# Both feed-forwards with scaling, rounding and transposing of x in one step, and a new order of pieces on each engine

## The diff under test

Scaling x (amax, scale, value, magnitude) and rounding and transposing it (round, xq, turn x, xqT) get the same lag, so every later piece has a lag smaller by one. Three steps instead of four are laid into the attention, and the steps on their own are 3 to 9 instead of 4 to 10, seven as before. FEED_ORDER is new for GpSimd, VectorE and ScalarE; TensorE's is unchanged. The functions of the pieces and the last tiles written by hand are unchanged.

```diff
-FILL_STEPS = 4
+FILL_STEPS = 3
...
-TURN_O, PROJ, SCALE_X, TURN_X, UP_, QUANT_H, TURN_H, DOWN, X2, STORE = range(10)
+TURN_O, PROJ, SCALE_X, UP_, QUANT_H, TURN_H, DOWN, X2, STORE = range(9)
+TURN_X = SCALE_X
 
 FEED_ORDER = {
-    "pool": (("xq", TURN_X), ("rstd", PROJ), ("xb", TURN_O), ("hq", QUANT_H)),
-    "dve": (("on", TURN_O), ("x2", X2), ("h", QUANT_H), ("x round", TURN_X), ("x1", PROJ), ("h scale", QUANT_H),
-            ("var", PROJ), ("h rinv", QUANT_H), ("x amax", SCALE_X), ("h value", QUANT_H), ("x scale", SCALE_X),
-            ("shift", PROJ), ("x value", SCALE_X), ("h round", QUANT_H)),
-    "act": (("silu", UP_), ("onT", TURN_O), ("h mag", QUANT_H), ("xn", PROJ), ("xqT", TURN_X), ("x mag", SCALE_X),
-            ("hT", TURN_H)),
+    "pool": (("xb", TURN_O), ("xq", TURN_X), ("rstd", PROJ), ("hq", QUANT_H)),
+    "dve": (("x2", X2), ("x amax", SCALE_X), ("x scale", SCALE_X), ("x value", SCALE_X), ("on", TURN_O),
+            ("x round", TURN_X), ("h", QUANT_H), ("h scale", QUANT_H), ("h rinv", QUANT_H), ("h value", QUANT_H),
+            ("x1", PROJ), ("var", PROJ), ("h round", QUANT_H), ("shift", PROJ)),
+    "act": (("x mag", SCALE_X), ("silu", UP_), ("onT", TURN_O), ("xqT", TURN_X), ("h mag", QUANT_H), ("hT", TURN_H),
+            ("xn", PROJ)),
...
-FEED_STEPS = 11
+FEED_STEPS = 10
```

## What the kernel has to compute

```python
x = x + attn_a(layernorm(x))        # causal, 16 heads
x = x + ffn(layernorm(x))           # feed-forward A
x = x + attn_b(layernorm(x))        # local window and global keys
x = x + ffn(layernorm(x))           # feed-forward B

def fp4_quant_dequant(x):           # blocks of 16
    scale = max(max(abs(xb)) / 6, 1e-12)
    return round_to_grid(xb / scale) * scale

def ffn(x, w_gate, w_up, w_down):   # 256 -> 704 -> 256, every operand goes through fp4_quant_dequant
    h = silu(q(x) @ q(w_gate).T) * (q(x) @ q(w_up).T)
    return q(h) @ q(w_down).T
```

## Where the time went without the edit

| | before |
|---|---|
| time, two runs | 499.89 and 509.37 us, median 504.63 |
| the profiled execution | 498.32 us, span 496.6 us on the slowest core |
| busy TensorE, VectorE | 431.6 us (87%), 366.6 us (74%) |
| busy ScalarE, GpSimd | 228.1 us (46%), 179.4 us (36%) |
| steps of feed-forward A on their own | from 195 us |
| steps of feed-forward B on their own | 413.5 to 475.7 us |
| last tiles of feed-forward B | 475.7 to 496.6 us |

### Profiler output for the unedited kernel

How to read it: one execution, slowest core, us unless ns; L and a number is a source line. 1 busy time by engine, 2 the same in 40 slices (tenths; PEclk the granted TensorE clock), 3 DMA queues, 4 the chain that set the end, 5 groups by cost and what they waited for, 6 DMA issues and landing times.

```text
span 496.6 us, 8798 instructions; the slowest of 8 cores (491.9 to 496.6 us)
## 1 busy us (share of the span) xinstructions
PE 431.6 (87%) x3292; PEld 256.4 (52%) x3296; DVE 366.6 (74%) x754; ACT 228.1 (46%) x441; POOL 179.4 (36%) x227
## 2 busy tenths in 40 slices
PE   1997989999799798789999992489999977789997
PEld 1562323433233444567777562365664444567775
DVE  4339798899999785899897793546774174899882
ACT  3640426678377484433434542126457743334231
POOL 1851200326637324344223454005354741343221
PEclk9998789999799899999999996669999998999999
DMA  7357633110201205000000255566000000000001
GB/s 170 123 156 190 172 88 69 32 30 2 59 2 38 86 1 146 7 0 1 1 2 0 59 169 147 159 168 157 5 5 3 1 0 2 1 1 11 22 12 42
DMA packets 22072, 29.07 MB, mean 59 GB/s; under 512 B 5246, under 2 KB 18686, under 8 KB 21326
## 3 DMA queue, kind: packets, MB, share of 16 engines
q1 hardware_dynamic: 16840, 23.99, 17.7%
q10 hardware_dynamic: 5190, 4.52, 3.3%
HBM read 20.14 MB, written 6.59 MB: 54 GB/s over the span
## 4 chain that ended last, share of the span: by engine, by line
PE 66%; DVE 10%; issue 6%; DMA 5%; SPq 5%; ACT 4%; POOL 3%; ACTq 0%; POOLq 0%; DVEq 0%
PE bank L1170 18%; PE bank L2028 14%; PE bank L1648 12%; PE bank L2102 7%; DVE aA_nmax L1108 4%; PE bank L746 3%; PE bank L2057 3%; PE bank L2087 2%; DMA parts_B<-pB_part 2%; SPq L1432 1%; ACT aA_prob L1149 1%; PE bank L2041 1%; PE bank L542 1%; DMA x_sb<-x 1%; SPq L289 1%
## 5 line engine op out<-in xcount | busy, mean ns | idle before, releaser
L1149 ACT ACTIVATE aA_prob<-bank 128x512 f32<-128x512 f32 (+1 forms) x152 | 76.6, 584 | 56.8 <-PE bank L1170 56.2
L1170 PE MATMUL bank<-qk_qk 99*128 99x512 bf16 (+7 forms) x384 | 93.8, 352 | 9.7 <-DVE aA_nmax L1108 4.3
L1108 DVE TENSOR_REDUCE aA_nmax<-bank 128x1 f32<-128x512 f32 (+3 forms) x152 | 90.0, 651 | 9.0 <-PE bank L1170 8.8
L1170 PEld LDWEIGHTS bank<-qk_qk 96*128 96x128 bf16 (+1 forms) x384 | 34.4, 101 | 69.2 <-DVE aA_nmax L1108 32.9
L1648 PE MATMUL bank<-qk_qk 96*32 96x160 bf16 (+7 forms) x784 | 45.8, 263 | 11.1 <-issue 9.2
L1089 POOL TENSOR_SCALAR_AFFINE_SELECT aA_prob<-aA_prob 128x512 f32<-128x512 f32 x32 | 26.0, 825 | 73.2 <-ACT aA_prob L1149 73.1
L1170 PE MATMUL bank<-aA_prob,vq 128*32 128x512 f32 (+3 forms) x384 | 41.2, 505 | 1.8 <-POOL aA_prob L1089 1.8
L1606 ACT ACTIVATE aB_prob<-bank 128x512 f32<-128x512 f32 (+1 forms) x64 | 33.2, 575 | 17.4 <-PE bank L1648 17.1
L1648 PEld LDWEIGHTS bank<-qk_qk 96*32 96x32 bf16 (+3 forms) x784 | 28.5, 111 | 18.9 <-issue 9.0
L1492 POOL TENSOR_SCALAR_AFFINE_SELECT aB_prob<-aB_prob 128x512 f32<-128x512 f32 x32 | 20.3, 635 | 38.2 <-ACT aB_prob L1606 38.2
L1512 DVE TENSOR_REDUCE aB_nnear<-bank 128x3 f32<-128x480 f32 (+1 forms) x44 | 26.0, 636 | 9.7 <-PE bank L1648 9.6
(11 more groups left out here) (217 smaller groups left out, 864.1 us busy)
## 6 DMA issues: line engine op xcount, KB each, us to landing
qk_qk<-parts_A SPq DMA_DIRECT2D x36, 128.0 KB, 2.8
qk_qk<-parts_B SPq DMA_DIRECT2D x36, 128.0 KB, 2.8
parts_B<-pB_part ACTq DMA_DIRECT2D x8, 256.0 KB, 2.7
qk_qk<-pA_part SPq DMA_DIRECT2D x24, 64.0 KB, 2.1
parts_A<-pA_part SPq DMA_DIRECT2D x4, 384.0 KB, 3.8
pB_tab<-rope_d SPq DMA_DIRECT2D x1, 1536.0 KB, 8.4
qk_qk<-parts_B SPq DMA_DIRECT2D x24, 64.0 KB, 2.6
x_sb<-x SPq DMA_DIRECT2D x4, 256.0 KB, 6.8
```

The lines of the kernel that those rows point to most:

```text
L1108: nc.vector.tensor_reduce(dst, src, AX.X, ALU.max, negate=True).then_inc(s["m_taken"], 1)
L1149: nc.scalar.activation(dst, src, ACT.Exp, scale=SCALE).then_inc(s["e_taken"], 1)
L1170: return nc.tensor.matmul(out, lhsT, rhs, start=start, stop=True, skip_group_check=True)
```

## Expected

TensorE was taken as the bound in the feed-forwards' own steps, VectorE close behind. The sum 498.3 + 7 + 7 - 5 - 2 = 505 us, lowered for engines slipping past one another, gave 504 us, range 495 to 511.

## Timing with the edit

The kernel now needs 3.0% more time.

The changed kernel takes 515.93 us (median of 12 runs), the kernel before 500.71 us beside it (10 runs). The ratio is 1.0295, with a 95% interval of 1.0275 to 1.0314. In some executions two or more cores show a lower granted clock than the others and the time is longer: the ratio leaves these out, and since the profiled execution of the changed kernel is one of them (cores 0 and 1), its rows here are of core 6, which ran at the higher clock and was shown before. The span of core 6 went from 496.6 to 509.3 us.

What follows compares the result with a forecast made beforehand.

Steps and rivals of the forecast that it cites:

- the chain to h: On VectorE, from TensorE's step start through x2 and the chain of x to h: about 4.2 us.
- the late steps: The last of the feed-forwards' own steps, where up waits for h: from 8.3 to about 10 us.
- the earlier start of feed-forward B: First gate of B: tile 0's transpose waits for the third tile's onT, not the fourth's; about 5 us earlier.
- the bubble at xn: Earlier steps, xn last and x amax first: each step of an already full VectorE gains about 0.7 us.
- what the steps cost: The feed-forwards' own steps: 6 to 8 us more per feed-forward, entered in the sum as 7 each.
- the earlier start of feed-forward A: A's start, which hangs on the weights too: gains perhaps 1 to 2 us, entered as 2.
- the last microsecond: Forecast lowered from 505 to 504 us, since engines may slip past one another more than the count lets them.
- The other side: Early steps' waits of 1 to 1.8 us vanish, h is never late; with the earlier starts 492 us.
- What the moved work costs: One tile's work moved from attention into own steps: nearly 2 us of TensorE, about 3 of VectorE per feed-forward.

## Looking back

### Why the prediction was right in its direction and too small in its size

**The main cause.** The new order on VectorE puts h, which frees the PSUM bank for the next tile's up matmuls, behind the whole chain of x, and the new order on ScalarE lets a late up come back through h mag. Exchanging only h and x round on VectorE brought the changed kernel from 2.95% over the kernel before to 1.03% (504.05 us), two thirds of the loss. Putting only h mag ahead of xqT on ScalarE brought it to 1.77% (508.68 us). Both, with on first on VectorE, brought it to 0.20% (500.21 us), with the pipeline still one step shorter. The new orders in the long pipeline were slower than the change itself (531.76 us). An order close to the old one does not suit the short pipeline either: with on, x2 and h first on VectorE and x mag behind onT on ScalarE it took 511.23 us, and TensorE waited 7.3 us in A for xq.

**Right: the chain to h and the late steps.** The prediction summed 4.2 us from the start of a step to the end of h and forecast late steps of about 10 us instead of 8.3. The trace shows 4.3 us, in a step with a new tile, and 10.3 us. For the late steps this is in part luck: they have no on, which shortens the sum, but VectorE waits 0.48 us in them for x mag, which the sum did not have. There it is 4.1 us from x2 to the end of h (478.17 to 482.23).

**Right: the earlier start of feed-forward B.** It was put at about 5 us, because the transpose of the first tile's x would wait for the third tile's onT and no longer for the fourth's. From the last gate matmul of A to the first one of B the median of the six cores at the higher clock went from 155.1 to 149.8 us.

**Right, for the steps it met: the bubble at xn.** xn comes last on ScalarE and x amax, which reads it, early on VectorE; this was put at about 0.7 us a step. VectorE was idle for 0.67 us ahead of x amax in the middle steps, 2.2 us in three steps of A.

**Wrong: what the steps cost, put at 6 to 8 us for each feed-forward.** From the first to the last gate matmul they cost 11.6 us more in A and 10.0 in B (medians of the same cores). Most of the miss lies in two middle steps, for which the prediction priced little beside the bubble at xn. In A on core 6, two steps of the kernel before and then of the changed kernel:

```profile
core 6: us, PE busy (x) PEld busy (x) DVE busy (x) ACT busy (x) POOL busy (x), PEclk, DMA share, GB/s
211.00:219.80 8.80, 7.29 (x35) 5.18 (x35) 8.56 (x21) 2.86 (x7) 3.92 (x4) 1.00 0.00 0
219.80:229.70 9.90, 9.90 (x47) 7.71 (x48) 9.62 (x22) 4.57 (x11) 3.92 (x4) 1.00 0.00 0
...
207.20:219.50 12.30, 9.41 (x37) 5.95 (x35) 9.14 (x20) 3.15 (x7) 3.74 (x5) 0.86 0.01 1
219.50:233.60 14.10, 11.56 (x49) 8.48 (x47) 11.16 (x24) 5.19 (x12) 3.73 (x5) 0.88 0.00 0
```

Two things stood at nothing in the sum. The first is ScalarE: h mag stands behind xqT there, xqT behind turn x, turn x behind up, up behind h. VectorE waited 4.3 us for h mag in A, a wait that was 0.9 us before; h mag put ahead alone was worth 1.2% (2.95 to 1.77), 5.9 us. The second is what happens to TensorE in the middle steps: it passes the first steps in 7.3 and 7.4 us, then waits for on in each of the next two, 2.6 and 2.5 us, and its clock falls, so that one up took 4.33 us instead of 2.63. What a fall costs shows between cores of the same execution: core 4 had one fall in A where cores 2, 3, 5 and 7 had two, and its stretch is 72.0 us where theirs is 73.6. Two falls are thus some 3.2 us of the 11.6, an estimate from these rows; TensorE's busy time agrees with it, 63.98 us against 60.71 in the kernel at 500.21 us, which has the same work and full clock in A on that core.

**Wrong: the earlier start of feed-forward A, 1 to 2 us.** The first gate came at 193.2 to 195.6 us on the cores before and at 191.5 to 197.1 us after, with the same median, 195.1. Less work in the attention's gaps brought nothing there.

**Wrong: the last microsecond.** One was taken off the sum because engines may slip past one another. No row shows such a gain; as they read, it is TensorE's running ahead that ends in the waits for on.

**The other side.** The prediction's way to 492 us was that TensorE's early waits vanish, because xqT no longer stands behind h mag and xn on ScalarE, and that h is never late. The first half came true in its size: the waits ahead of turn o fell from 4.4 to 1.0 us in A. What part h mag has in that is open, since with h mag alone put back ahead of xqT they were 1.3 us, and in the kernel at 500.21 us 2.5. The second half did not hold: TensorE waited for h four times in A, 3.3 us. So the time ended above the range of 495 to 511 us, on the side forecast.

**What the moved work costs** is not settled: with the three moves the stretch of A is 65.6 us against 62.0. TensorE's busy time there is 60.71 us against 57.48, at full clock in both, so 3.2 us more, where the prediction counted nearly 2 for the turn o, turn on and projection of one more tile; why it is more stays open. On core 6 the two stretches are 3.6 and 2.1 us longer than before, and the gap between them is 6.1 us shorter.

### What to carry to other kernels

When a pipeline with in-order engines gets a new order, follow each loop that leaves an engine and comes back within one step, over all engines: the piece that frees a bank for the busiest engine goes ahead of work that is only needed later in the step, but not ahead of all of it. Here h did best between x value and x round; ahead of the whole chain of x it made turn x wait for xq (511.23 us). A wait that the profile gives to one piece may be a symptom: moving on ahead only moved the wait to h (519.78 us, slower still), while exchanging h and x round gave back two thirds, though no row of waits named x round. Check a new order against the order of the other engines too; here xqT ahead of h mag on ScalarE made VectorE wait 4.3 us for h mag where it had waited 0.9.

### What the runs showed of the hardware

With x round just ahead of h value on VectorE (the kernel at 511.23 us), GpSimd's xq took 1.20 us instead of 0.62, the same multiplication on the same shape. Beside it ran h value, a VectorE operation of 0.88 us with two operands in SBUF (h and its reciprocal scale), which had started 0.16 us earlier; in the changed kernel xq runs beside h = silu(gate) * up, which reads one of its two from PSUM, and takes 0.62. The Trainium skill, GPSIMD Engine Reference, section 1 (Specifications), says that GpSimd's SBUF interfaces are shared with VectorE and contend with VectorE instructions with two SBUF inputs; these two durations agree.

TensorE's clock fell within the changed feed-forwards, though TensorE was busy for 87% of the stretch of A: after waits of 2.5 to 2.6 us for on the next matmuls of up took up to 0.795 us each instead of 0.459, the lower level of 1.2 GHz; the granted clock of the two steps of A in which it fell was 0.86 and 0.88 on core 6, and full again in the step behind them. Not every such wait was followed by a fall: of the four in A and B all were on cores 2, 3, 5 and 7, three on core 6 and one on core 4. With h mag alone ahead of xqT, a wait of 1.91 us in A was followed by one too. Where it followed, a wait cost more than its own length: the eight matmuls of up took 4.33 us instead of 2.63, 1.7 us more.
